# Six sample slots and tile results stored by row number in a two-layer decoder with routed experts

**Profile.** How to read it: one execution, slowest core, us unless ns; L and a number is a source line. 1 busy time by engine, 2 the same in 40 slices (tenths; PEclk the granted TensorE clock), 3 DMA queues, 4 the chain that set the end, 5 groups by cost and what they waited for, 6 DMA issues and landing times.

```text
span 1093.6 us, 19946 instructions
## 1 busy us (share of the span) xinstructions
PE 931.4 (85%) x7490; PEld 734.6 (67%) x7490; DVE 681.5 (62%) x1995; ACT 404.2 (37%) x965; POOL 253.5 (23%) x384
## 2 busy tenths in 40 slices
PE   6579899888879999888999999989999997478940
PEld 4455578665655777666867887868778886367940
DVE  6997962559687543888785465784875365533124
ACT  2354334342532334433533544435343443112310
POOL 5410320115212210251221111340121112321025
PEclk9696999888888999988999999999999998599975
DMA  9996000000000000013210213314211031599912
GB/s 329 372 328 205 1 11 20 11 21 30 11 1 1 10 21 11 26 35 122 88 63 25 83 29 128 122 50 149 98 63 51 24 102 54 196 326 320 359 61 86
DMA packets 40734, 110.51 MB, mean 101 GB/s; under 512 B 5464, under 2 KB 25568, under 8 KB 39904
## 3 DMA queue, kind: packets, MB, share of 16 engines
q1 hardware_dynamic: 37568, 100.85, 27.2%
q0 software_dynamic: 3072, 8.39, 2.4%
HBM read 96.90 MB, written 35.13 MB: 121 GB/s over the span
## 4 chain that ended last, share of the span: by engine, by line
PE 60%; DVE 22%; issue 5%; DMA 5%; ACT 4%; POOL 2%; SPq 0%; POOLq 0%; DVEq 0%; ACTq 0%
PE ps L624 42%; PE ps L629 7%; PE ps L636 6%; DMA G<-ys_d,back_idx 3%; PE ps L700 2%; DVE PT L1021 2%; DVE stat L954 1%; ACT PT L1344 1%; DMA EW<-ys_d,back_idx 1%; PE ps L767 1%; DVE PT L974 1%; DVE sm L970 1%; DVE PT L979 1%; DVE X L1269 1%; POOL mv L1496 1%
## 5 line engine op out<-in xcount | busy, mean ns | idle before, releaser
L1496 POOL TENSOR_TENSOR stat<-stat,mhalf 128x1 f32<-128x1 f32 x112 | 66.2, 591 | 453.8 <-DVE stat L956 453.8
L624 PE MATMUL ps<-wall,XT 128*128 128x256 f32 (+1 forms) x448 | 137.2, 434 | 9.4 <-ACT XT L1311 4.3
L624 PEld LDWEIGHTS ps<-wall,XT 128*128 128x128 f32 x448 | 82.0, 199 | 36.5 <-issue 18.3
L636 PE MATMUL ps<-KB 32*128 32x128 f32 (+1 forms) x2048 | 81.1, 297 | 20.7 <-ACT PT L1344 4.9
L636 PEld LDWEIGHTS ps<-KB 32*128 32x128 f32 (+1 forms) x2048 | 68.5, 198 | 39.4 <-issue 28.9
L1021 DVE TENSOR_REDUCE PT<-ps 128x8 f32<-128x1024 f32 x64 | 75.3, 1219 | 26.8 <-PE ps L636 26.8
L624 PE MATMUL ps<-wgu,XT 128*128 128x352 f32 x256 | 85.1, 487 | 0.6 <-ACT XT L1311 0.6
L629 PE MATMUL ps<-cst,PT 128*128 128x128 f32 x512 | 79.0, 295 | 7.6 <-DVE PT L1012 4.6
L624 PE MATMUL ps<-XT,wall 128*128 128x128 f32 x640 | 77.1, 276 | 1.7 <-ACT XT L1361 1.5
L624 PEld LDWEIGHTS ps<-XT,wall 128*128 128x128 f32 x640 | 74.6, 192 | 5.6 <-ACT XT L1361 2.8
L629 PEld LDWEIGHTS ps<-cst,PT 128*128 128x128 f32 x512 | 62.7, 151 | 20.6 <-issue 10.1
(11 more groups left out here) (215 smaller groups left out, 1741.6 us busy)
## 6 DMA issues: line engine op xcount, KB each, us to landing
EW<-moe_w SPq DMA_DIRECT2D x31, 514.0 KB, 3.8
EW<-moe_w SPq DMA_DIRECT2D x31, 512.0 KB
PT<-moe_w SPq DMA_DIRECT2D x12, 514.0 KB, 5.9
PT<-moe_w SPq DMA_DIRECT2D x12, 512.0 KB, 7.1
XS<-xs_d SPq DMA_DIRECT2D x35, 128.0 KB, 2.4
ys_d<-YB SPq DMA_DIRECT2D x35, 128.0 KB, 3.9
wall<-wts SPq DMA_DIRECT2D x1, 4104.0 KB, 21.4
Y<-xTg SPq DMA_DIRECT2D x16, 128.0 KB, 2.2
```

The lines of the kernel that those rows point to most:

```text
L624: last = k.e.matmul(o, a, b, start=(i == 0), stop=(i == len(pairs) - 1))
L636: last = k.e.matmul(ps[:, at, c * P:(c + 1) * P], lhsT[lane, c * P:(c + 1) * P], rhs[lane, c * P:(c + 1) * P], start=True, stop=True)
L1496: return k.e.tensor_tensor(v[:, 7:8], v[:, 8:9], mhalf[:, :], ALU.pow)
```

**Old kernel.**

- median of three runs: 1094.01 us (1091.22 to 1097.14)
- the profiled execution's own time: 1095.46 us
- its span in the profile: 1093.6 us
- mean granted TensorE clock: 0.917 of full speed
- TensorE (matmul) busy: 931.4 us, 85%
- VectorE busy: 681.5 us, 62%
- ScalarE busy: 404.2 us, 37%
- GpSimd busy: 253.5 us, 23%
- chain that ended last: PE 60%, DVE 22%, issue 5%, DMA 5%, ACT 4%, POOL 2%

**Task.**

```python
x = _layernorm(x + retention(x) @ o_w.T)                    # scan over tokens, 16 heads
x = _layernorm(x + xattn(x, ctx, rope=True))                # cross attention, 128 keys, 16 heads
x = _layernorm(x + fp4_ffn(x))                              # blockwise fp4 of x, h and the weights
x = _layernorm(x + linear_attn_and_gelu_mlp(x))
x = _layernorm(x + xattn(x, ctx, rope=False))
# in each xattn:
#   v = ctx @ Wv.T + bv;  out = softmax(q k / 4) v;  return out @ Wo.T + bo
# experts:
probs = softmax(x @ gate_w + gate_b)
gates, expert_idx = top_k(probs, 2)
h = relu(einsum('nc,ech->neh', x, w1) + b1)
expert_out = einsum('neh,ehc->nec', h, w2) + b2
x = _layernorm(x + sum_over_the_two(gates * expert_out[expert_idx]))
```

**Change tried.** Six samples are under way instead of four; the slots' buffers are shared more tightly (the exponentials and the quantizer's temporaries lie over other rows of the slot), and per-slot semaphores are counted by engine. A scattered row is one element longer: it carries the number of the row in `ys_d` to which its result goes, so a sample's two scatters, with different numbers, are made one after the other with a GpSimd copy between. GpSimd stores each tile's result by an indirect DMA to those rows (unused rows of a tile go to dump rows). The three rows of a token (two results, and its own row with the experts' b2 added, saved there after routing) lie side by side, and a join fetches a sample with one plain load of 384 KB; all joins wait for the second batch's table, and their buffers lie over those of the slots. V's bias is multiplied by the output weights once for each attention and added to that block's output bias; V's rows are then copied by ScalarE. The two copies out of PSUM for a tile move from VectorE to ScalarE. The diff, cut to its core:

```diff
-NS = 4
+NS = 6
@@
-    yield piece(2.1, [K, V], [("d", 0.76, V), ("A", 0.38, K), *[("s", 0.5, None)] * load])
+    yield piece(2.1, [K, V], [("A", 0.38, K), ("A", 0.45, None), ("d", 0.42, V), *[("s", 0.5, None)] * load])
...
+def plan_router():
+    for n in range(B):
...
+        yield piece(0.4, [(n, "rank")], [("D", 0.78, (n, "rank")), ("P", 1.16, None), ("L", 2.6, (n, "half sent"))],
+                    [(n - 2, "sent")] * (n > 1))
+        yield piece(work=[("P", 1.4, None), ("L", 2.6, (n, "sent"))], needs=[(n, "half sent")], alone=True)
+        if n == BATCHES[batch_of(n)][-1]:
+            yield piece(work=[("D", 2.6, ("table", batch_of(n)))], needs=[(n, "rank")], alone=True)
...
 def plan_join():
     for what, n in join_turns():
         if what == "fetch":
...
+            yield piece(work=[("S", 0.5, None), ("L", 2.6, (n, "fetched"))], alone=True,
+                        needs=[(n, "saved"), ("table", len(BATCHES) - 1),
+                               *(("stored", x) for x in range(NT) if TILE_OF[x][0] == batch_of(n))])
@@
-        X6 = sb("X6", B, D)
+        X6 = sb("X6", NS, XW)
...
+        xs_d = [nc.dram_tensor(f"xs_d{b}", (xs_rows[b], XW), F32, kind="Internal").ap() for b in range(len(BATCHES))]
+        ys_d = [nc.dram_tensor(f"ys_d{b}", (4 * P + 3 * P * len(BATCHES[b]), D), F32, kind="Internal").ap()
                 for b in range(len(BATCHES))]
...
+        def join_rows(n):
+            j = n - BATCHES[-1][0]
+            if j >= 0:
+                return KB_all[:, 3 * D * j:3 * D * (j + 1)]
+            return slot_rows[:, :, :, :].rearrange("p s a b -> p (s a b)")[:, 3 * D * n:3 * D * (n + 1)]
+
+        def token_rows(n):
+            b = batch_of(n)
+            lo = 4 * P + 3 * P * (n - BATCHES[b][0])
+            return ys_d[b][lo:lo + 3 * P, :].rearrange("(p k) d -> p (k d)", k=3)
...
+        def pe_fold(k):
+            for a in range(2):
+                u, wo = F["bo", a], v3(w("o" + "02"[a]), D)
+                yield
+                claim(k, u)
+                k.wait_ge(spread, 2 * a + 2)
+                k.wait_ge(ld_w[1 + a], 16)
+                mm(k, ps[:, u.at, 0:D], [(bv_all[:, c, :], wo[:, c, :]) for c in range(2)]).then_inc(filled[u.at], 1)
+                yield
...
 def dve_attention (V of each sample)
-            e.tensor_tensor(VS[:, s, 0:H * (DH + 1)].rearrange("p (h d) -> p h d", h=H)[:, :, 0:DH],
-                            v3(ps[:, u.at, D:2 * D], DH), v3(bkv[:, D:2 * D], DH), ALU.add).then_inc(emptied[u.at], 1)
 def act_attention
+            e.copy(VS[:, s, 0:H * (DH + 1)].rearrange("p (h d) -> p h d", h=H)[:, :, 0:DH],
+                   v3(ps[:, u.at, D:2 * D], DH)).then_inc(scalar[s], 1)
...
 def dve_join
                 if what == "join":
...
-                    for i in range(2):
-                        if b < len(BATCHES) - 1:
-                            k.wait_ge(gathered[i], 16 * (n + 1))
-                        else:
-                            k.wait_ge(gathered_last[(n - BATCHES[b][0]) // 2], 64)
...
+                    k.wait_ge(fetched[n], 16)
+                    for i in range(2):
+                        e.scalar_tensor_tensor(out=x6, in0=rows_[:, i * D:(i + 1) * D], scalar=mx8[:, n, i:i + 1], in1=x6,
+                                               op0=ALU.mult, op1=ALU.add).then_inc(joined, 1)
+                        k.wait_ge(joined, 2 * n + i + 1)
...
 def dve_tiles
                 if what == "turn":
-                    e.tensor_copy(XST[x % 2][:, :, :], v3(ps[:, u.at, 0:D], P)).then_inc(emptied[u.at], 1)
-                elif what == "down":
...
-                    e.tensor_copy(YB[i][:, :], ps[:, u.at, 0:D]).then_inc(emptied[u.at], 1)
...
+                    k.e.tensor_tensor(place[:, x % 4:x % 4 + 1], XS[i][:, D:XW], k_("dump")[:, x % 4:x % 4 + 1],
+                                      ALU.max).then_inc(placed, 1)
 def act_tiles
+                if what == "turn":
+                    act_copy(k, M["xT", x], XST[x % 2])
+                elif what == "down":
...
+                    k.e.copy(YB[i], ps[:, u.at, 0:D]).then_inc(emptied[u.at], 1)
 def pool_router
...
-                for i in range(2):
-                    k.e.indirect_dma_start(xs_d[b], bass.IndirectOffsetOnAxis(ap=idx[:, n, i:i + 1], axis=0),
-                                           X6[:, n, :], None).then_inc(scattered[n % 2], 16)
+                k.e.indirect_dma_start(xs_d[b], bass.IndirectOffsetOnAxis(ap=idx[:, n, 0:1], axis=0), X6[:, slot(n), :],
+                                       None).then_inc(scattered[n % 2], 16)
+                yield
+                k.wait_ge(scattered[n % 2], sent(n) - 16)
+                k.e.tensor_copy(X6[:, slot(n), D:XW], k_("dest")[:, 2 * n + 1:2 * n + 2]).then_inc(redirected, 1)
+                k.wait_ge(redirected, n + 1)
+                k.e.indirect_dma_start(xs_d[b], bass.IndirectOffsetOnAxis(ap=idx[:, n, 1:2], axis=0), X6[:, slot(n), :],
+                                       None).then_inc(scattered[n % 2], 16)
...
+        def pool_tiles(k):
+            for what, x in tile_turns():
+                if what == "store":
+                    u, i = M["y", x], HOME["store"][x][0]
+                    k.wait_ge(placed, x + 1)
+                    k.wait_ge(emptied[u.at], u.out)
+                    k.e.indirect_dma_start(ys_d[TILE_OF[x][0]],
+                                           bass.IndirectOffsetOnAxis(ap=place[:, x % 4:x % 4 + 1], axis=0), YB[i],
+                                           None).then_inc(ys_stored[i], 16)
+                yield
 def sp_join
+                if what == "fetch":
+                    k.wait_ge(tab_ready, len(BATCHES))
+                    k.wait_ge(saved[slot(n)], 16 * (turn(n) + 1))
...
+                    k.e.dma_start(join_rows(n), token_rows(n)).then_inc(fetched[n], 16)
```

More of the change, by code:

```diff
@@ L47 @@
 TILES = [2 * len(b) + E - 1 for b in BATCHES]
+TILE_OF = [(b, j) for b in range(len(BATCHES)) for j in range(TILES[b])]
+NT = len(TILE_OF)
 NTMAX = max(TILES)
@@ L101, in use, with count @@
         return Fill(at, prior, self.full[at], self.out[at], self.full[at + 1] if tiled else 0)
+VECTOR = ["scanned", "scanned", "ss", "var", "normed", "roped", "roped", "var", "normed", "xn", "xq", "xn", "hy", "xn", "hy",
+          "var", "normed", "var", "normed", "k1", "var", "normed", "var", "normed", "var", "normed"]
+SCALAR = ["squared", "squared", "v", "abs", "silu", "silu", "abs", "abs", "gelu", "v"]
+GPSIMD = ["rs", "root", "with bo", "turned", "turned", "root", "hq", "hq", "root", "root", "root", "twice", "root",
+          "with bo", "root"]
+def count(steps, n, name, i=0):
+    at = [j for j, step in enumerate(steps) if step == name][i]
+    return n // NS * len(steps) + at + 1
 class Program:
@@ L225, in batch_of, with plan_fold @@
 def batch_of(n):
     return next(b for b, samples in enumerate(BATCHES) if n in samples)
[L230 to L234, removed]
-def tile_turns():
-    for b in range(len(BATCHES)):
[L241 to L245, removed]
+def plan_fold():
+    for a in range(2):
+        yield piece(work=[("A", 0.5, ("spread", a))], needs=[("w", a), *[("F", "bo", 0)] * a], alone=True)
+        yield piece(0.9, [("F", "bo", a)], [("D", 0.41, ("F", "bo", a))])
@@ new lines, with homes @@
+ROOM = {"rows": (2, 4), "load up": (2, 6), "load down": (2, 6), "store": (2, 4)}
+def homes(what):
+    last, uses, out = {}, {}, []
+    for x, (b, j) in enumerate(TILE_OF):
+        i = j % ROOM[what][b == len(BATCHES) - 1]
+        uses[i] = uses.get(i, 0) + 1
+        out.append((i, last.get(i), uses[i]))
+        last[i] = x
+    return out
+HOME = {what: homes(what) for what in ROOM}
+def tile_turns():
+    kinds, after = ("rows", "load up", "load down"), {}
+    for what in kinds:
+        for x in range(NT):
+            after.setdefault((what, HOME[what][x][1]), []).append((what, x))
+    new = sorted((x, kinds.index(what), what) for kind in kinds for what, x in after[kind, None])
+    for b in range(len(BATCHES)):
+        lo = TILE_OF.index((b, 0))
+        yield from ((what, x) for x, kind, what in new if TILE_OF[x][0] == b)
+        for at in range(lo, lo + TILES[b] + 2):
+            if at < lo + TILES[b]:
@@ L246, in tile_turns @@
                 yield "turn", at
-            if at + ahead["rows"] < hi:
-                yield "rows", at + ahead["rows"]
-            if lo < at <= hi:
+                yield from after.get(("rows", at), [])
+            if lo < at <= lo + TILES[b]:
                 yield "up", at - 1
-            if lo < at and at - 1 + ahead["load up"] < hi:
-                yield "load up", at - 1 + ahead["load up"]
+                yield from after.get(("load up", at - 1), [])
             if at >= lo + 2:
@@ L254, in tile_turns @@
                 yield "down", at - 2
-            if at >= lo + 2 and at - 2 + ahead["load down"] < hi:
-                yield "load down", at - 2 + ahead["load down"]
-            if at >= lo + 2:
```

(152 more changed lines are left out.)

340 lines of the change are left out of this document (160 added, 180 removed).

**After the run.** Change in run time: -3.9%.

The changed kernel takes 1051.74 us (median of four runs, 1046.72 to 1054.78) against 1093.3 us of the kernel before (four runs too, one more than ahead of the prediction): ratio 0.9611, 95% interval [0.9565, 0.9658], 41.6 us less. The profiled execution took 1054.78 us.

A forecast was written before the change was run, and what follows sets the result against it. TensorE was taken to do the samples up to about 925 us, held back by dependencies, not VectorE. The sum 1094 - 51 + 2 - 3 - 6 gave about 1036, put at 1040 us for some loss by the order; range 1005 to 1082 us.

The forecast's parts named there:

- The largest step: Samples, 60 to 600 us: six slots raise TensorE's full-clock share from 0.825 to 0.91, 51 us less.
- V's bias leaving VectorE: Samples' stretch: V's bias leaves VectorE for one fold, said to help a little; no size given.
- Its premise: From 600 to 800 us VectorE is busy 62 to 70%, so dependencies inside four samples bound, not VectorE.
- The feared loss: First batch's tiles start too late to fill TensorE's gaps and crowd the end: about 1104 us; slower had chance 0.07.
- The start: Start of the kernel: loading two more slots costs about 2 us.
- The stretch behind the samples: Between 925 and 980 us, routing to the last tiles' weights: scatters and parted joins together -3 us.
- a sample's second scatter: Behind the samples: a sample's two scatters now follow one another, about +4 us at the last sample.
- parting the joins from the tiles' copies: Behind the samples: joins and tile copies part ways, about -7 us.
- The tail: End of the kernel: eight joins with plain loads take 18 us instead of about 26; with the later store, -6 us.
- the last store: End of the kernel: the last store by GpSimd lands about 2 us later than the 1.69 us of before.

**Why the prediction came near the time, and which of its steps failed.**

The prediction was 1040 us (1005 to 1082), 54 us faster; measured 1051.74 us, 41.6 us faster. The main cause of the 41.6 us is the two more slots, as putting parts back shows (ratios to the kernel before, run beside each): with four slots in the changed kernel 1072.6 us (0.9836), and with V's rows copied by VectorE as well 1088.2 us (0.9925). So the six slots give about 25 us (0.9836 to 0.9611), V's copy on ScalarE about 10 us, measured with four slots, and the joins, stores and other parts together about 8 us. With six slots and V's copy on VectorE the time was 1057.8 us (0.9657): on that side six slots give 29 us and the copy 5, the latter with intervals that touch. That the forecast lies within 12 us of the measured time is in part luck: it put 51 us on the slots, and what they gave less came from terms that it had at nothing or too small.

**The largest step failed: that six slots raise TensorE's share under the samples to 0.91.** The prediction put the share of full-clock work (TensorE's busy time times its granted clock) from 60 to 600 us at 0.91 instead of 0.825 and took 51 us from it. It came to 0.856, and the same kernel with four slots has 0.864. From 60 to 400 us, where no expert tile runs in either, the work is 281.4 us with six slots and 283.3 with four, against 269.6 before: there two more slots add nothing. From 400 to 600 us four slots do 183.1 us, eight of the first batch's tiles and part of a ninth among it, and six slots 181.1 us without a tile (before: 175.8 with five): the samples come forward, but TensorE is no fuller. Most of the rise over the kernel before came with V's copy on ScalarE (with the copy on VectorE 0.832 with four slots and 0.844 with six), to which the prediction gave no number; it named only V's bias leaving VectorE, as a small help.

**Its premise was an average.** "VectorE is busy 62 to 70% there, so it doesn't bound" was read from stretches of 160 to 200 us (whose rows give 67 to 71%). In shorter ones the load is uneven. The kernel before, the changed one, and the changed one without the quantizer's two rounding passes (busy us (xinstructions) of PE, PEld, DVE, ACT, POOL, then PEclk, DMA share, GB/s):

```profile
100.00:140.00 40.00, 35.48 (x157) 24.25 (x156) 35.45 (x97) 14.93 (x41) 11.47 (x19) 1.00 0.01 1
140.00:180.00 40.00, 39.05 (x250) 32.72 (x249) 18.86 (x60) 15.78 (x46) 6.90 (x11) 1.00 0.05 14
```

```profile
140.00:180.00 40.00, 34.37 (x139) 23.11 (x140) 37.56 (x100) 11.94 (x32) 12.21 (x18) 0.91 0.00 0
180.00:220.00 40.00, 39.66 (x237) 31.80 (x236) 26.49 (x85) 14.01 (x39) 8.23 (x18) 1.00 0.03 8
220.00:260.00 40.00, 40.00 (x264) 35.68 (x263) 14.45 (x40) 18.66 (x59) 7.33 (x12) 1.00 0.07 20
```

```profile
140.00:180.00 40.00, 38.67 (x191) 27.69 (x190) 29.96 (x100) 12.73 (x36) 10.99 (x23) 1.00 0.00 1
```

With six slots VectorE is nearly full from 140 to 180 us (37.56 of 40), 27.8 us of it with the fp4 quantizer, and TensorE is busy 34.37 us at a clock of 0.91; in the two slices behind, TensorE is full and VectorE's load falls to 14.45 us. The slots start together and come to the same work at about the same time: the kernel before has its slice of quantizer work from 100 to 140 us, all four samples in it. Without the two rounding passes VectorE has 29.96 us in that slice, TensorE 38.67 at full clock, and the time fell by 20 us, to 1033.9 us, with 50 us less of VectorE; from 60 to 220 us TensorE then does 15.2 us more at full clock. That shows VectorE's share in it; how much of the rest is the planned order was not separated.

**The six slots' gain came mostly from another place.** This is read from one profiled execution of each kernel. Added up to 850 us, TensorE's work at full clock is 738.5 us with six slots and 740.8 us with four (with 36.8 and 30.0 us in the first 60): no lead. But the four-slot kernel has then done nearly all of the first batch's tiles, and the six-slot kernel has put the samples first: they end at 841.5 us instead of 887.9, with 35 tiles left instead of 24. While the last samples are routed and sent and the last batch's weights come in, those 11 tiles keep TensorE at work: 58.3 us at full clock from 850 to 925 us, against 47.9. Eleven tiles more cost 32.2 us there (180.8 less 148.6), and their absence from the samples' stretch goes with an end 46.4 us earlier. With 0.5 us more in the tail that is the 13.7 us between the two profiled executions; the medians are 21 us apart, since the profiled one was the fastest of its runs with four slots and the slowest with six, so some 7 us of the gain are in no trace. With V's copy on VectorE in both, six slots lead by 7.2 us at 850 us (728.9 against 721.7 us) and by 5.7 us more from 850 to 925 us. When the first batch was made of the first six samples, TensorE's work from 400 to 600 us rose by 10 us, its work from 850 to 925 us fell to 34.3 us, and the time stayed at 1050.5 us: what tiles give early they take away from the end. The feared loss, late tiles that crowd the end to 1104 us, did not come: the tiles did start late, behind 600 us, but with six fewer left at the end the time was the same.

**The start, put at +2 us for loading two more slots, gains.** In the first 60 us TensorE does 36.8 us at full clock (41.37 at 0.89) against 31.4 before (37.89 at 0.83).

**The stretch behind the samples was put at -3 us and grew.** The prediction had +4 us there for a sample's second scatter and -7 us for parting the joins from the tiles' copies. With four slots the stretch has 24 tiles instead of 23 and lasts 148.6 us instead of 140.4, 4.5 us more than one tile at 3.74 us accounts for. TensorE's waits for VectorE's copies of tile rows, 9.1 us before, have gone, as forecast (for ScalarE's copies it waits 2.2 us in the changed kernel). Three things stand against that in the traces. TensorE's longest wait for a tile's rows in DRAM to arrive is 13.7 us with four slots and 13.4 with six, where it was 5.2. A sample's two scatters now follow each other on the chain: 3.27 and 2.65 us for the last sample with four slots, so the second adds some 3 us, and with six, beside the weights of the first batch's tiles, longer ones in a row; the chain of the changed kernel:

```profile
849.40 6.02 DMA xs_d<-X,idx
...
859.83 5.69 DMA xs_d<-X,idx
...
868.99 5.96 DMA xs_d<-X,idx
...
875.47 4.85 DMA xs_d<-X,idx
```

That is 22.5 us of the chain, where +4 us was forecast for the last sample's second scatter; much of it passes under tile work that TensorE has to do anyway (it is busy 26.65 of the 30 us from 850 to 880). And the last batch's steady pace is slower: two tiles take 7.98 us, with a copy by ScalarE in the chain, where one took 3.74 us in the chain before (1013.94 to 1017.68 us):

```profile
965.03 0.38 ACT KB L1546
965.46 3.78 PE ps L665 x24
969.24 0.22 PE ps L670 x2
969.46 3.53 PE ps L665 x24
973.01 0.38 ACT work L1546
```

So the copies that were to free the tiles from the joins put themselves into the tiles' chain, 0.25 us a tile. That the copies' engine causes it is read from the chain and was not tried. With the loads of the first batch's joins moved 45 us later the time was 1056.2 us, not less, so the order of their loads isn't the cost.

**The tail was put at -6 us and gave -10.** From the last product to the end it took 41.0 us and takes 30.7. The mechanism was right: eight joins at 2.10 us each against 2.3 forecast, and the last store lands in 2.41 us against 1.69 before, where about 2 us more were forecast.

**What to carry to other kernels.**

An engine's busy share over a long stretch doesn't tell whether it bounds: with units that start together, look at stretches as short as one phase before counting on more units in flight. Work that can wait can fill a stretch where the machine would otherwise stand idle, here between the last sample and the last batch's first tile; using it up earlier moved the idle time here and didn't remove it. Moving V's copies, 13 us of a busy VectorE, gave back some 10 us with four slots and about 5 with six; in the tiles' short chain a moved copy seems to cost instead: look at which chain each copy stands in.

**What was not expected of the hardware.**

The same indirect store of a tile's result, 128 rows of 1 KB, landed 2.41 us after its issue at the end of the kernel, with no weights coming in, and 4.2 to 5.3 us after it while they came in (285 GB/s from 880 to 925 us; the chain at 913.62 and 894.50 us):

```profile
894.50 5.29 DMA ys_d<-work,place
...
913.62 4.23 DMA ys_d<-work,place
```

The Trainium skill, DMA: Bandwidth & Descriptors, section Latency and other measured facts, says that a transfer's fixed cost is smaller when the HBM is lightly loaded. The trace agrees in direction, 2.41 us against 4.2 to 5.3 us, but these times hold the moving of the 128 KB too, so they don't show the fixed part by itself.

V's copy out of PSUM, 128x256, took 374 ns on ScalarE in the changed kernel and 415 ns on VectorE with the copy put back (medians of 32).
